# A new order of work over three groups, one-pass keys of two heads and bf16 bias rows in a transformer layer with experts

### What does this kernel compute?

```python
def tok(atom_ids, adj_mat, rel_dist, ...):            # 64 x 128 tokens, width 64
    weighted = where(adj_mat & ~eye(n), rel_dist, 0)
    neighbor_feats = einsum('bij,bjd->bid', weighted, neighbor_embed[atom_ids]) * w_rd
    h = concatenate([atom_embed[atom_ids], neighbor_feats], -1) @ w1 + b1
    h = silu(layernorm(h) * gamma + beta)
    return h @ w2 + b2
def attn(x, ...):                                     # 8 heads of 32
    q, k, v = (einsum('bsm,hmd->bshd', x, W) + b for W, b in (...))
    scores = einsum('bqhd,bkhd->bhqk', q, k) / sqrt(32)
    allowed = (j < i) & (j % 2 == 1) | (i == j)
    pattern = softmax(where(allowed, scores, -inf), axis=-1)
    z = einsum('bkhd,bhqk->bqhd', v, pattern)
    return einsum('bqhd,hdm->bqm', z, W_O) + b_O
def ffn(x, ...):                                      # 16 experts, hidden 128, the top 2 of each token
    probs = softmax(x @ gate_w + gate_b)
    top_probs, top_idx = top_k(probs, 2)
    dispatch = sum(one_hot(top_idx, 16) * (top_probs / sum(top_probs))[..., None], axis=-2)
    hidden = silu(einsum('bsd,edh->bseh', x, w1)) * einsum('bsd,edh->bseh', x, w2)
    return einsum('bseo,bse->bso', einsum('bseh,eho->bseo', hidden, w3), dispatch)
h = tok(x, mask, rel_dist)
h = h + attn(layernorm(h))
h = h + ffn(layernorm(h))
```

### Which lines change?

Each engine takes its work in a new order. The matmuls that only stream data into a free bank (`keep_streaming`) are gone. Part of the token work runs two groups ahead; the second half's output projection runs in the next body. The keys of heads r and r + 4 are made together: their weights share 128 rows, split in a high and a low part, and the moving operand is `parts_t`, the transposed y with its own high half and low half, so that both passes are float32r. `y_tok` holds y twice, and one set of transposes serves both the whole y and its parts. The low part is subtracted after the transposes. Bias rows are three bf16 parts in place of two float32r parts. Score banks now hold heads 0 to 3 and 4 to 7 instead of one sequence each.

```diff
             def body(g):
 
-
-                if there(g, 1):
-                    mask(g + 1)
-                    one_hots(g + 1)
+                if there(g, 2):
+                    one_hots(g + 2)
+                    mask_cast(g + 2)
+                if there(g, -2):
+                    fill(g - 2)
+                if there(g, 2):
+                    mask_product(g + 2)
                 if there(g, -2):
                     send(g - 2, 0, 4)
                     send(g - 2, 4, 8)
                 if there(g, -1):
                     route(g - 1)
-                if there(g, -1):
-                    fill(g - 1)
...
 
+            def h_bias(g):
+
+                wait(pe, z_ready, g + 1)
+                mm(ps_tok[:], ones_row[0:65, :], b2_rows[0:65, :, :].rearrange("p i f -> p (i f)").unsqueeze(1)
+                   .broadcast_to([65, GB, P]), stop=False)
+
             def tok_w2(g):
-                wait(pe, z_ready, g + 1)
-                mm(ps_tok[:], ones_row[0:33, :].bitcast(F32R), b2_rows[0:33, :, :].rearrange("p i f -> p (i f)").unsqueeze(1)
-                   .broadcast_to([33, GB, P]).bitcast(F32R), stop=False)
                 wait(pe, hs_ready, g + 1)
                 for p in range(NP):
                     last = mm(ps_tok[:, 2 * p * P:2 * (p + 1) * P], hs[:, p, :],
...
 
-            def att_y(g):
+            def turn_y(g):
+
                 wait(pe, y_ready, g + 1)
-                pair_transposes(ps_g0, y_tok).then_inc(y_psum, 1)
-
-            def turn_parts(g):
-                wait(pe, y_split, g + 1)
                 wait(pe, v_ready[3], g)
                 wait(pe, slot_ready, g - 1)
                 for b in range(GB):
-                    last = pe.transpose(ps_g1[:, b * P:(b + 1) * P], y_parts[:, b, :, :].rearrange("p i f -> p (i f)"),
-                                        ident[:])
+                    last = pe.transpose(ps_g1[:, b * P:(b + 1) * P],
+                                        y_tok[:, b, :, :].rearrange("p i f -> p (i f)"), ident[:])
                 last.then_inc(parts_psum, 1)
 
             def keys(g, i):
 
-                wait(pe, yt_ready, g + 1)
-                if i == 1:
-                    wait(pe, parts_ready, g + 1)
-                for h in range(4):
-                    last = mm(ps_g[i][:, h * P:(h + 1) * P], a_bd[:, 4 * i + h, :], y_t[:, :, HALF:P],
-                              start=(h == 0))
+                wait(pe, parts_ready, g + 1)
+                if i == 0:
...
+                for c in range(2):
+                    mm(ps_scores[:, c, :], ident_b[:], causal[:], stop=False)
                 for par in range(2):
-                    mm(ps_scores[:, par, :], ident_b[:], causal[:], stop=False)
-                for par in range(2):
-                    at = slice(par * D, (par + 1) * D)
-                    last = mm(ps_scores[:, par, :], y_t[at, p, 0:P], g_sb[at, :, p, :], start=False)
+                    b = 2 * p + par
+                    for c in range(2):
+                        at = slice(c * D, (c + 1) * D)
+                        last = mm(ps_scores[:, c, par * 2 * P:(par + 1) * 2 * P], y_t[at, b, :], g_sb[at, :, b, :],
+                                  start=False)
                 last.then_inc(s_psum[p], 1)
-
-            def keep_streaming(g, n):
-
-                wait(pe, diag_ready, g + 1)
-                for _ in range(n):
-                    mm(ps_pt[:], ident_b[:], causal[:])
...
                     out = ps_z[:, par, 3 * P:4 * P]
-                    mm(out, ones_row[0:33, :].bitcast(F32R), bo_rows[0:33, :, :].rearrange("p i f -> p (i f)").bitcast(F32R),
-                       stop=False)
+                    mm(out, ones_row[0:65, :], bo_rows[0:65, :, :].rearrange("p i f -> p (i f)"), stop=False)
                     for c in range(2):
...
             pe.wait_ge(dve_const, WO_AT)
 
             def body(g):
 
-
                 scores(g, 0)
-                if there(g, 1):
-                    tok_embed(g + 1)
+                values(g, 0)
+                values(g, 1)
+                diagonal(g)
+                values(g, 2)
+                if there(g, -1):
+                    project_out(g - 1, 1)
+                if there(g, 1):
                     tok_weighted(g + 1)
-                keep_streaming(g, 3)
+                values(g, 3)
+                if there(g, 1):
+                    tok_neighbors(g + 1)
                 scores(g, 1)
-                keep_streaming(g, 6)
                 if there(g, -1):
                     gate_y(g - 1)
-                if there(g, 1):
-                    tok_neighbors(g + 1)
+                turn_probs(g, 0)
                 if there(g, -1):
                     gate(g - 1)
-                turn_probs(g, 0)
-                if there(g, 1):
-                    tok_z(g + 1)
                 turn_probs(g, 1)
                 attend(g, 0)
+                if there(g, 1):
+                    tok_z(g + 1)
                 attend(g, 1)
+                turn_probs(g, 2)
+                if there(g, 1):
+                    h_bias(g + 1)
+                turn_z(g, 0)
                 if there(g, 1):
                     tok_w2(g + 1)
-                turn_probs(g, 2)
+                project_out(g, 0)
+                turn_probs(g, 3)
+                if there(g, 2):
+                    tok_embed(g + 2)
                 if there(g, -1):
                     rank(g - 1)
-                turn_z(g, 0)
-                turn_probs(g, 3)
-                project_out(g, 0)
-                if there(g, 1):
-                    att_y(g + 1)
-                    turn_parts(g + 1)
                 attend(g, 2)
+                if there(g, 1):
+                    turn_y(g + 1)
                 attend(g, 3)
                 if there(g, 1):
+                    keys(g + 1, 1)
                     keys(g + 1, 0)
-                    keys(g + 1, 1)
+                turn_z(g, 1)
+                if there(g, 1):
...
-                wait(act, y_psum, g + 1)
+            def high_parts(g):
+
+                wait(act, parts_psum, g + 1)
+                wait(act, v_psum[1], 2 * g)
+                wait(act, qk_psum[1], g)
+                act.activation(parts_t[:].rearrange("p b t -> p (b t)").bitcast(F32R), ps_g1[:], ACT.Copy)\
+                   .then_inc(y_high, 1)
+
+            def whole_y(g):
+                wait(act, parts_psum, g + 1)
                 wait(act, s_psum[1], g)
-                src = ps_g0[:, 0:2 * P].rearrange("p (c t) -> p c t", c=NP)
-                act.activation(y_t[:], src, ACT.Copy).then_inc(yt_ready, 1)
-
-            def turn_parts(g):
-                wait(act, parts_psum, g + 1)
-                act.activation(parts_t[:].rearrange("p b t -> p (b t)").bitcast(F32R), ps_g1[:], ACT.Copy)\
-                   .then_inc(parts_ready, 1)
+                act.activation(y_t[:].rearrange("p b t -> p (b t)"), ps_g1[:], ACT.Copy).then_inc(yt_ready, 1)
 
             def keys(g, i):
                 wait(act, g_psum[i], g + 1)
-                act.activation(g_sb[:, 4 * i:4 * i + 4, :, :].rearrange("p h c k -> p (h c k)"),
+                wait(act, s_psum[1], g)
+                act.activation(g_sb[:, 2 * i:2 * i + 2, :, :].rearrange("p r b k -> p (r b k)"),
                                ps_g[i][:], ACT.Copy).then_inc(g_ready[i], 1)
...
 
             def body(g):
 
-
-                if there(g, -1):
-                    gate_squares(g - 1)
-                if there(g, 1):
-                    tok_nbr(g + 1)
-                    tok_wt(g + 1)
-                if there(g, -1):
-                    rstd(g - 1, ss_c, rs_c, c_stats, c_rstd)
                 softmax(g, 0)
-                if there(g, 1):
-                    tok_squares(g + 1)
-                    rstd(g + 1, ss_a, rs_a, a_stats, a_rstd)
                 if there(g, -1):
                     gate_y(g - 1)
+                turn_probs(g, 0)
+                if there(g, 1):
+                    rstd(g + 1, ss_a, rs_a, a_stats, a_rstd, z_ready)
+                turn_probs(g, 1)
                 softmax(g, 1)
-                turn_probs(g, 0)
                 if there(g, 1):
                     tok_exp(g + 1)
-                turn_probs(g, 1)
+                    tok_sigmoid(g + 1)
+                turn_probs(g, 2)
+                own_softmax(g, 1)
+                turn_z(g, 0)
+                if there(g, 1):
+                    h_squares(g + 1)
+                    set_resid(g + 1)
+                    rstd(g + 1, ss_b, rs_b, b_stats, b_rstd, y_ready)
+                if there(g, 2):
+                    tok_nbr(g + 2)
                 if there(g, -1):
                     gap(g - 1)
-                turn_probs(g, 2)
-                high_weights(g)
-                turn_z(g, 0)
-                if there(g, 1):
-                    h_squares(g + 1)
-                    set_resid(g + 1)
-                    rstd(g + 1, ss_b, rs_b, b_stats, b_rstd)
-                    att_yt(g + 1)
```

(217 more changed lines are left out.)

132 lines of the change are left out of this document (78 added, 54 removed).

### Where does the old version spend its time?

The page is one execution under the profiler, slowest core; times in us unless marked ns, Lnnn a source line. Parts: engine busy times, 40 slices in busy tenths (PEclk is TensorE's granted clock), DMA queues, the critical chain, the costliest instruction groups (busy, mean ns, idle before and its releaser), DMA issues.

```text
span 1104.8 us, 15931 instructions
## 1 busy us (share of the span) xinstructions
PE 805.6 (73%) x4200; PEld 609.1 (55%) x4201; DVE 404.9 (37%) x1029; ACT 352.1 (32%) x854; POOL 408.3 (37%) x536
## 2 busy tenths in 40 slices
PE   4797888888788878888878988975165665566560
PEld 3565565666555656565665756654164564455450
DVE  4526436345353543525445253453121111111113
ACT  2533433334333343333443334240021222212210
POOL 7304152241522415223252222323334544554560
PEclk9989888859868978677896668595566767666755
DMA  7400010000100101010010100000322222121007
GB/s 128 100 1 25 15 39 17 22 24 14 39 12 26 31 7 39 6 33 19 19 39 5 34 0 19 10 10 20 85 62 55 59 60 55 51 53 49 26 22 233
DMA packets 72777, 43.12 MB, mean 39 GB/s; under 512 B 30963, under 2 KB 65779, under 8 KB 72755
## 3 DMA queue, kind: packets, MB, share of 16 engines
q1 hardware_dynamic: 61844, 28.91, 10.8%
q0 software_dynamic: 8704, 13.26, 3.8%
q10 hardware_dynamic: 2206, 0.68, 0.2%
HBM read 25.35 MB, written 17.47 MB: 39 GB/s over the span
## 4 chain that ended last, share of the span: by engine, by line
PE 51%; another core or an unknown queue 13%; DVE 12%; issue 11%; ACT 6%; SPq 2%; DMA 2%; POOL 1%; DVEq 0%; ACTq 0%; POOLq 0%
PE bank L575 18%; PE ps_z L575 17%; PE ps_scores L575 8%; PE bank L748 3%; DVE row_max L1418 3%; DVE probs L1428 2%; PE bank L770 1%; ACT probs_t L1112 1%; PE bank L667 1%; PE bank L936 1%; DMA ew_high<-expert_out 1%; ACT zt L1118 1%; ACT probs L1228 1%; POOL expert_out L565 1%
## 5 line engine op out<-in xcount | busy, mean ns | idle before, releaser
L565 POOL DMA_INDIRECT expert_out<-y_rows,ends x144 | 137.8, 957 | 156.9 <-DVE y_rows L1664 113.6
L530 POOL DMA_INDIRECT sorted_rows<-rows,slot_u x128 | 125.3, 979 | 126.4 <-issue 105.4
L497 POOL COPY picked_before<-picked_all 128x16 bf16<-128x16 bf16 x16 | 8.4, 528 | 352.3 <-DVE picked L1515 352.3
L575 PE MATMUL bank<-ew_sb,probs 128*128 x288 | 59.2, 368 | 74.5 <-ACT probs L1228 68.6
L575 PEld LDWEIGHTS ps_z<-v_odd,probs_t 128*128 128x128 f32 x512 | 91.4, 268 | 20.5 <-issue 15.3
L575 PEld LDWEIGHTS bank<-ew_sb,probs 128*128 128x128 f32 x288 | 53.2, 272 | 86.6 <-issue 86.2
L575 PE MATMUL ps_z<-v_odd,probs_t 128*128 128x66 f32 x512 | 97.3, 354 | 0.8 <-DVE resid L1464 0.8
L1112 ACT ACTIVATE probs_t<-bank 128x512 f32<-128x512 f32 x64 | 37.9, 592 | 106.7 <-PE bank L748 105.3
L748 PE MATMUL bank<-ident,probs 128*128 128x128 f32 x256 | 53.4, 347 | 21.3 <-ACT zt L1118 12.4
L916 PE MATMUL bank<-ident,pads 128*128 128x128 f32 x144 | 32.8, 372 | 44.2 <-issue 22.6
L575 PE MATMUL ps_z<-pv_even,ident 64*64 64x264 f32 x128 | 59.3, 555 | 0.0
(11 more groups left out here) (253 smaller groups left out, 1725.7 us busy)
## 6 DMA issues: line engine op xcount, KB each, us to landing
pads<-sorted_rows SPq DMA_DIRECT2D x144, 65.0 KB
rel_sb<-_fside_BSS_rel_dist_dram SPq DMA_DIRECT2D x32, 128.0 KB
ids_sb<-in_x_dram SPq DMA_DIRECT2D x16, 200.0 KB
expert_out<-y_rows,ends POOLq DMA_INDIRECT x144
ew<-in_L_ffn_w_dram SPq DMA_DIRECT2D x4, 512.0 KB, 9.0
sorted_rows<-rows,slot_u POOLq DMA_INDIRECT x128
ew<-expert_out SPq DMA_DIRECT2D x4, 512.0 KB
ew_high<-expert_out SPq DMA_DIRECT2D x4, 512.0 KB
```

The lines of the kernel that those rows point to most:

```text
L530: pool.indirect_dma_start(sorted_rows, bass.IndirectOffsetOnAxis(ap=slot_u[:, k, b:b + 1], axis=0), rows[:, k, b, :], None).then_inc(rows_ ...
L565: pool.indirect_dma_start(expert_out, bass.IndirectOffsetOnAxis(ap=ends[:, q, u, 1:2].bitcast(U32), axis=0), y_rows[:, q, u, :], None).the ...
L575: return pe.matmul(out, lhsT, rhs, start=start, stop=stop, skip_group_check=True)
```

### How fast was the old version?

| what | value |
|---|---|
| median of three runs | 1103.57 us (1102.45 to 1116.52) |
| the profiled execution, its time and its span | 1106.66 us, 1104.8 us |
| TensorE matmul, busy | 805.6 us (73%), x4200 |
| VectorE, busy | 404.9 us (37%) |
| ScalarE, busy | 352.1 us (32%) |
| GpSimd, busy | 408.3 us (37%) |
| mean granted clock of TensorE | 0.743 of full speed |
| chain that ended last, by engine | PE 51%, DVE 12%, issue 11%, ACT 6% |

### What happened to the run time?

| | median | range | runs |
|---|---|---|---|
| before | 1105.25 us | 1094.96 to 1118.04 | 10 |
| after | 961.0 us | 950.19 to 969.63 | 10 |

The medians lie 144 us apart. The kernel before took 1105 us here and 1128 and 1117 us on the chips of the two later sets, so kernels are compared by their ratio to the kernel before on the same chip. Microseconds derived from a ratio are on the scale of 1105 us.

A forecast was written before the change was run, and what follows sets the result against it. TensorE was taken to bound the sixteen-group stage. About 65 us of removed work plus 50 us of filled idle time, less 25 us for waits and clock, gave about 90 us: 1103.6 to 1015 us, range 960 to 1075.

The forecast's parts named there:

- the experts' stage: The kernel's tail after the group stage, some 358 us, was to keep its work and its time.
- the effect of the new order: Group stage: moved TensorE work fills 50 us of idle time, against 25 us taken off for returning waits and clock.
- The work term: Group stage: fillers, cheaper keys, one pair of y transposes and bf16 bias rows together take about 65 us off TensorE.
- the deduction: Group stage: filler time that was waiting returns as idle, and more idle stretches or less dense work cost clock: 25 us.
- half of the idle time fills: Group stage: work moved between the score blocks and ahead of ScalarE waits fills 50 of TensorE's 101 us idle.
- such a stretch: Group stage: after TensorE was busy 0.79 us of 3, the clock fell from 1.00 to 0.50 and stayed there.
- What it feared of the fillers: Group stage: part of the fillers' time was waiting anyway and returns as idle; without their dense work the clock may fall.
- The fillers, counted as 32.3 us of plain work: Nine filler matmuls per group cost 32.3 us in the group stage, counted as work that leaves TensorE.
- The danger that the prediction named: Without fillers the group stage's clock could stay at 1.2 GHz; the chance of a slower kernel was 0.07.
- The 1165 us: Kernel time if the whole group stage ran at 1.2 GHz, its work then needing some 700 us; chance of slower 0.07.
- The keys, 12 to 16 us: Group stage: float32 keys of 2.05 us become eight float32r matmuls of about 1.2 us, saving 12 to 16 us.
- The transposes and the bias rows: One pair of y transposes gone, about 5 us; bf16 bias rows save perhaps half of 19.8 us and more, say 12.

### Why the prediction missed the size

The forecast was 1015 us, a gain of 90; the kernel took 961.0 us against 1105.25, a gain of 144 us, at the bottom edge of a range of 960 to 1075 and, by the ratio of 0.866, just below it (956 us). The direction was right, and the experts' stage kept its time as expected (317.8 and 316.7 us). The step that failed is the effect of the new order: the prediction gave it 25 us net (50 us of idle time filled, less 25 us for waits and clock), and it measured about 78 us, by the estimate below more than half of it through the clock, which the prediction had counted as a loss.

**The main cause.** Real work of TensorE (values, the diagonal, an output projection, the neighbours' transposes and products) now stands between the two halves of the scores, while VectorE reads the first half. With that block alone moved ahead of both halves the changed kernel took 1050.71 us, at 0.960 of the kernel before instead of 0.866: some 104 us by the ratios, 90 us between the profiled spans. Most of it is clock: the mean granted clock of the group stage was 0.82 with the block between the halves and 0.74 without, and idle time of the stage rose by only 19.6 us. Over the whole kernel TensorE was busy 731.3 instead of 663.3 us on the same work, 68 of the 90 us. It is the largest single effect measured here, but not a share to be added to others: removed work and order act on each other through the clock. The kernel before had nine filler matmuls per group around the second half, and with such fillers in both arrangements the block's place was worth less, some 56 us (0.941 against 0.890). The other parts of the order (token work two groups ahead, the later output projection, the new layout of the score banks) were not tested alone.

**Order against work.** The prediction laid 65 us to removed work and 50 to the order, less 25 for side effects. With the new order and all the old work on TensorE the kernel was at 0.929 of the time of before: the order gives 7.1%, about 78 us, and the removed work 6.3%, about 70 us, each within some 15 us. The work term was nearly right, the order was undersized and the deduction was wrong. The work term came from rows that cover 14 of the 16 groups, so for all of them it would have been about 74 us.

**The term "half of the idle time fills", 50 us.** This step had the wrong mechanism. With all the old work still there, the new order took the idle time of the group stage from 110.5 to 85.4 us, half of what was forecast. In the changed kernel, with less work to cover the waits, it was 100.2 us. The old waits did all but go (26.0 us on ScalarE ahead of the gate; 12.4 us on VectorE between the halves became 3.0), but new ones came: 23.4 us on VectorE ahead of the keys, 17.3 us on ScalarE ahead of the attention product. The larger part of what the order gave came as clock: the stage's time at 1.2 GHz fell from 305 to 239 us, an estimated 33 us at half the difference, against 25 us of idle time.

**The deduction of 25 us for waits that return and for the clock.** As a whole it had the wrong sign. Time at 1.2 GHz fell from 305 to 199 us of the stage. Half of that difference, 53 us, is an estimate of what it was worth, and part of it is time of work that is no longer there. The kernel before had 101 us of idle time in 640 us, in many stretches, and the clock fell behind them; the prediction showed such a stretch and then did not price what closing the one between the halves would return. What it feared of the fillers was small in the new order: taking them out there returned no idle time (101.5 us with them, 100.2 without) and took the clock from 0.84 to 0.82.

**The fillers, counted as 32.3 us of plain work.** Leaving them out of the old order made the kernel slower, 1.027 of the time of before, with the stage's clock at 0.70 instead of 0.78. Putting them back into the new order cost about 26 us. So the 32.3 us were a gain only together with the new order. The danger that the prediction named, that the clock falls without fillers, was real in the old order. It did not go as far as half rate throughout, and the new order lifted it. The 1165 us that the prediction gave for half rate throughout do not come out of its own numbers: 538.57 us at a clock of 0.77 are 415 us at full rate and 365 after the 50 us taken off, not 392, and 365 us make 730 us at half rate, not 700, so the kernel would have been near 1194 us. The slowest kernel measured took 1141 us.

**The keys, 12 to 16 us.** This term was about right. Per group the eight float32 matmuls took 2.05 us at 2.4 GHz and 3.78 us at 1.2 GHz, and the eight float32r ones take 1.21 and 2.08 us, close to the prediction's 1.2 us at the fast clock. In the stage the keys went from 44.6 to 25.9 us, though in eight of fifteen groups they run at 1.2 GHz throughout, behind a new wait for VectorE of up to 2.0 us that the prediction did not name. Float32 keys and two more transposes of y put into the changed kernel took it to 0.887 (0.869 to 0.904), about 23 us with an uncertainty as large. The transposes and the bias rows were not tested apart from the rest.

### What carries over to other kernels?

On an engine whose clock falls behind idle stretches, price a gap twice: its own length, and the work behind it that then runs at half rate (here one moved block opened 20 us more of idle time and made TensorE busy 56 us longer in the same stage). Look for real work to put into such a gap before you use fillers, and judge fillers only together with the order around them: the same nine matmuls were worth 2.7% in one order and cost 2.4% in the other. Before you compare the length of two instructions, compare the clock that each ran at: the cheaper keys looked no shorter in a slow group than the old ones in a fast group, and saved 1.7 us per group at the slow clock against 0.8 at the fast one.

### What did the runs show of the hardware?

The Trainium skill, in "TensorE: Matmul & The Clock Gate", Part 1, says that "the default state is throttled, and activity releases the throttle". The traces agree as far as waits go: the mean clock of the group stage fell from 0.78 to 0.70 and from 0.82 to 0.74 when bare waits replaced fillers or real work, and rose from 0.74 to 0.82 when fillers came back.

Unexpected was that a TensorE recorded as fully busy can stay at 1.2 GHz. In one group of the kernel before, it was busy for 1.95 of 3 us as the grant began to fall, and then busy without a gap through three windows while the grant was 0.50 throughout:

```profile
408.00:411.00 3.00, 1.95 (x15) 1.74 (x16) 2.22 (x10) 2.83 (x7) 0.00 (x0) 0.95 0.00 0
411.00:414.00 3.00, 3.00 (x12) 2.10 (x12) 2.64 (x10) 1.24 (x4) 1.09 (x4) 0.50 0.00 0
414.00:417.00 3.00, 3.00 (x11) 2.10 (x11) 2.31 (x6) 0.00 (x0) 2.71 (x6) 0.50 0.00 0
417.00:420.00 3.00, 3.00 (x9) 2.10 (x10) 0.87 (x2) 0.00 (x0) 2.50 (x3) 0.50 0.00 0
```

These are the float32 attention products of 66 columns and their neighbours. (After the window and its length each row gives the busy time of TensorE's matmuls, TensorE's weight loads, VectorE, ScalarE and GpSimd, then the granted clock, the DMA share and GB/s.) What brings the clock back in such a stretch was not tested; no run here changed the form of these matmuls alone.
